# Self-attention over four images: which engine splits x and which makes the queries' parts

### What does this kernel compute?

```python
# x: (4, 256, 64, 64) float32, so n = 4096 positions of each image; CK = 32
q = jnp.einsum('oc,bcn->bon', Wq, xf) + bq[None, :, None]      # 32 x 4096
k = jnp.einsum('oc,bcn->bon', Wk, xf) + bk[None, :, None]      # 32 x 4096
v = jnp.einsum('oc,bcn->bon', Wv, xf) + bv[None, :, None]      # 256 x 4096
att = jnp.einsum('bdi,bdj->bij', q, k) / jnp.sqrt(jnp.asarray(d_k, x.dtype))
att = jax.nn.softmax(att, axis=-1)
out = gamma * jnp.einsum('bcj,bij->bci', v, att).reshape(b, c, h, w)
cat = jnp.concatenate([out, x], axis=1)
fused = jnp.einsum('oc,bchw->bohw', Wf, cat) + bf[None, :, None, None]
```

### What was edited?

For all chunks, and not for 6 and 7 alone, ScalarE copies the queries' rows of `ps_p` with their bias to `q_raw`, and GpSimd makes from it the high part, its copy and the low part of the queries. x's low part is then made by VectorE for all chunks; before it was made by GpSimd for chunks 1 to 6 of an image and by VectorE for 0 and 7.

```diff
-    LATE = CHUNKS - 2
+    LATE = 0
...
                 kq_lo(c, C)
-                if c == CHUNKS - 2:
-                    split_x(C + 1, c + 1)
                 if start:
                     setup_values()
+                split_x(C + 1, c + 1)
                 values_lo(0)
                 values_lo(1)
```

### Where does the old version spend its time?

One profiled execution on the slowest core, in us unless ns is written; L12 is line 12 of the kernel. 1 busy time (PEld: TensorE's weight loads), 2 busy tenths in 40 slices (PEclk: granted clock), 3 DMA queues, 4 the chain that ended last, 5 costly groups with the idle time before them and its releaser, 6 DMA issues.

```text
span 1961.2 us, 46458 instructions
## 1 busy us (share of the span) xinstructions
PE 1942.1 (99%) x15656; PEld 1912.5 (98%) x15656; DVE 1683.6 (86%) x2700; ACT 1710.9 (87%) x2282; POOL 1413.3 (72%) x689
## 2 busy tenths in 40 slices
PE   9999999999999999999999999999999999999998
PEld 8899999999989999999998999999999999999998
DVE  7888989887888889888688888889868898888996
ACT  7899999997789999999788999999978899999996
POOL 3778777778477787777747777877765777777775
PEclk9999999999999999999999999999999999999999
DMA  4311111110321111111032111111104111111111
GB/s 144 84 22 18 16 22 22 21 18 16 125 73 23 20 17 17 22 21 22 12 132 65 23 22 18 17 18 21 22 12 136 38 23 22 21 18 17 19 22 17
DMA packets 297816, 69.70 MB, mean 36 GB/s; under 512 B 280528, under 2 KB 281296, under 8 KB 297680
## 3 DMA queue, kind: packets, MB, share of 16 engines
q1 hardware_dynamic: 296864, 67.90, 15.9%
q10 hardware_dynamic: 816, 0.13, 0.0%
HBM read 34.41 MB, written 33.55 MB: 35 GB/s over the span
## 4 chain that ended last, share of the span: by engine, by line
PE 94%; DVE 2%; POOL 1%; issue 1%; ACT 1%; DMA 0%; SPq 0%; DVEq 0%; ACTq 0%; POOLq 0%
PE ps_o L429 74%; PE ps_s L421 11%; PE ps_o L293 3%; PE ps_p L293 3%; PE ps_s L310 1%; DVE top L675 1%; PE ps_p L328 1%; PE ps_p L324 1%; ACT raw L514 0%; POOL kq_rest L921 0%; DMA raw<-wf1T 0%; DVE top_j L680 0%; POOL queries L924 0%; DVE lo L721 0%; DVE raw L716 0%
## 5 line engine op out<-in xcount | busy, mean ns | idle before, releaser
L875 POOL TENSOR_TENSOR raw<-raw,top_m 128x1024 f32<-128x1024 f32 x508 | 1208.6, 2412 | 259.8 <-DVE top_m L710 241.9
L429 PE MATMUL ps_o<-val_hi,hi 128*128 128x258 f32 x4096 | 1003.9, 283 | 7.2 <-DVE val_lo L789 7.2
L429 PE MATMUL ps_o<-val_lo,hi 128*128 128x256 f32 x4096 | 1001.6, 281 | 0.0
L429 PEld LDWEIGHTS ps_o<-val_hi,hi 128*128 128x128 f32 x4096 | 775.4, 190 | 8.5 <-DVE val_lo L789 5.7
L429 PEld LDWEIGHTS ps_o<-val_lo,hi 128*128 128x128 f32 x4096 | 772.9, 189 | 0.0
L721 DVE TENSOR_TENSOR lo<-ps_p,hi 128x1024 fp32r<-128x1024 f32 x512 | 622.5, 1216 | 153.7 <-ACT ps_p L602 147.8
L675 DVE TENSOR_TENSOR top<-ps_s,top 128x512 f32<-128x512 f32 x960 | 658.5, 686 | 65.9 <-ACT raw L514 12.2
L595 ACT ACTIVATE hi<-raw 128x1024 fp32r<-128x1024 f32 x508 | 539.4, 1062 | 146.1 <-PE ps_o L429 133.9
L429 PE MATMUL ps_o<-val_hi,lo 128*128 128x258 f32 x4096 | 600.3, 284 | 0.7 <-DVE lo L721 0.6
L514 ACT ACTIVATE raw<-ps_s 128x512 f32<-128x512 f32 x1024 | 553.3, 592 | 30.6 <-DVE top L675 5.4
L429 PEld LDWEIGHTS ps_o<-val_hi,lo 128*128 128x128 f32 x4096 | 537.6, 190 | 1.8 <-DVE lo L721 1.3
(11 more groups left out here) (76 smaller groups left out, 1103.9 us busy)
## 6 DMA issues: line engine op xcount, KB each, us to landing
xf<-x SPq DMA_DIRECT2D x32, 512.0 KB, 3.7
conv_d<-conv_st SPq DMA_DIRECT2D x64, 256.0 KB, 2.0
result<-conv_d SPq DMA_DIRECT2D x512, 32.0 KB, 1.8
out<-result SPq DMA_DIRECT2D x510, 32.0 KB, 1.6
raw<-wf2T SPq DMA_DIRECT2D x1, 256.0 KB, 5.0
raw<-wv SPq DMA_DIRECT2D x1, 256.0 KB, 4.2
raw<-wf1T SPq DMA_DIRECT2D x1, 256.0 KB, 5.4
raw<-wkqT ACTq DMA_DIRECT2D x1, 64.0 KB, 2.5
```

The source lines that it names most:

```text
L429: last = nc.tensor.matmul(ps_o[:, i, 0:width], p[:, t % 2, jl * I + i * P:jl * I + (i + 1) * P], v[:, j, 0:width], start=opens and jl == 0 ...
L875: nc.gpsimd.tensor_tensor(raw[:, slot], raw[:, slot], top_m[:, r].unsqueeze(1).broadcast_to((P, JQ, I)), ALU.subtract).then_inc(sub_done, 1)
```

### What were the times without the change?

| what | before |
|---|---|
| time, median of 3 runs | 1962.97 us |
| time of the profiled execution; its span | 1963.01 us; 1961.2 us |
| TensorE (PE), share of the span | 99% |
| VectorE (DVE) | 86% |
| ScalarE (ACT) | 87% |
| GpSimd (POOL) | 72% |
| granted TensorE clock, of full speed | 0.998 |
| image 1: starts of the key/query products of chunks 0 to 4 | 496.82, 504.14, 511.19, 518.73, 526.27 us |
| image 1: GpSimd's subtraction L921 in chunk 6; in chunk 7 | 2.16 us; 1.28 us |

### What was expected?

TensorE was taken to bound projection and attention; new waits of 3.0 to 4.1 us for each of three images and 1.4 to 2.5 for the first sum to 10.6 to 14.7 us, giving 1975 us, range 1968.5 to 1979.5.

### Faster or slower?

The kernel now needs 0.97% more time.

The changed kernel takes 1982.70 us (median of 4 runs, 1980.34 to 1983.13) against 1963.06 us before: 1.0097 times as long, 95% interval 1.0085 to 1.011. It is 19.6 us slower; 12 us were forecast.

The account below looks back on a forecast made before the run.

Parts of the forecast that it names:

- TensorE runs without a wait before, so what the change takes off GpSimd and VectorE brings nothing: Projection: GpSimd's 2.4 us split and 1.4 us of VectorE come off, but outside TensorE's path, so nothing is gained.
- The steady loop: Chunks 2 to 5: product-to-product loop through GpSimd's queries closes in 7.7 to 7.9 us against 7.54, waiting 0.2 to 0.4 each.
- Chunk 1 waits 0.65 to 0.87 us: Chunk 1, without a second set of scores, has a period of 7.05 us, so TensorE waits 0.65 to 0.87 us.
- Chunk 2 waits 0.2 to 0.4 us: Chunk 2, counted like chunks 3 to 5: 0.2 to 0.4 us of new waiting for GpSimd's queries.
- Chunk 0 waits 1.6 us in images 1 to 3: Before chunk 0's scores: GpSimd's queries ready at about 505.2, scores start at 503.66, so 1.6 us of waiting.
- Image 0 loses 1.4 to 2.5 us: First image: its chunk 0 is hidden behind the weights, leaving a loss of 1.4 to 2.5 us.
- The rival named: Projection: subtraction never meets VectorE's split, loop closes in 7.05 us, only chunk 0's wait stays; chance of same time 0.06.

### Why was the prediction wrong?

The cause of the slowdown is the one foretold: TensorE bounds the projection, it waits for the queries of the chunk before, and these come too late when GpSimd makes them in four steps. There are two such waits: ahead of chunk 0's scores, and ahead of the key/query products of chunks 1 to 6. With both taken out, the first by giving chunk 0's queries back to VectorE and its split of x to GpSimd, the second by letting the product wait for ScalarE's copy only, the kernel took 1962.15 us, as before (1963.06); with the first alone out it took 1973.24 us, with the second alone 1972.51 us, and changed in full 1982.70 us. The mechanism was right and its size too small: 10.6 to 14.7 us were forecast, 12 as the likeliest, with a range up to 1979.5 us, and 19.6 us came. Term by term:

- **TensorE runs without a wait before, so what the change takes off GpSimd and VectorE brings nothing.** Right: with both waits gone the time is that of before, 0.9995 times (0.9985 to 1.0004). One small wait was there before, up to 0.8 us for the keys' copy in the last chunk of images 1 to 3, and the change hardly moved it (2.5 us in all before, 2.1 after).
- **The steady loop, from one key/query product to the next, closes in 7.7 to 7.9 us for 7.54.** Right in kind and a little short: 7.96 us in chunks 3 to 5 of images 1 to 3, 7.9 in image 0; the 0.13 us from GpSimd's last step to the product was no term of the sum. The subtraction kept its 2.15 us. VectorE's split did start earlier, 2.51 us after ScalarE's keys for 2.68 in chunk 6 before, but it then met GpSimd's cast, took 1.58 us for 1.46 and ended hardly sooner, so that it overlapped the subtraction no less.
- **Chunk 1 waits 0.65 to 0.87 us.** Right where the clock stayed (0.8 us in images 0 and 3), and half of what came where it fell (1.6 us in images 1 and 2).
- **Chunk 2 waits 0.2 to 0.4 us.** Too little: 0.5 to 0.8 us in images 1 to 3. In images 1 and 3, where 0.8 and 0.7 us came, the split of x began just before GpSimd's second cast or with it, and not just before the subtraction, and the cast took 1.56 and 1.70 us for 0.61, a price of 0.95 and 1.09 us for the 0.87 that the subtraction pays; with chunk 0 given back, chunk 2 of all three images met the cast and took 8.28 us, for 8.0 in the chunks behind it. Besides, GpSimd's keys' cast came 0.45 us (image 1) and 0.25 us (images 2 and 3) after ScalarE's keys ended where 0.15 is usual; what held it the trace does not say.
- **Chunk 0 waits 1.6 us in images 1 to 3.** This is the step that failed: 2.7 to 3.15 us came, 8.7 in place of 4.8 over three images. The forecast let GpSimd's four steps run there at their undisturbed lengths. But VectorE's split of x falls on the first of them, a cast, which took 1.36 us for 0.61; the start of the scores adds 0.26 us behind the last step, which was no term either. With VectorE's split cut to 64 columns, chunk 0 lost 2.0 us, and the casts took 0.61 us each. In image 2 the clock fell early enough to add 0.4 us in chunk 0 itself.
- **Left out of the sum: the clock.** A stop of 2.5 us of idle TensorE was followed by a granted clock of 0.59 over 3 us in image 1, so at 1.2 GHz for most of them; it cost 0.8 us there and as much in image 2's chunk 1. In the projections of images 1 to 3 it never fell before the change, nor with chunk 0's stop taken out; with the stop it fell in two of the three images of the profiled execution, and in two of three also when the product waited for ScalarE's copy only, where it cost 1.5 us each. It is no more than a part of the miss: the fastest of the four runs had a granted clock of 0.999 and still took 1980.34 us, 17.3 more than before.
- **Image 0 loses 1.4 to 2.5 us.** Right: 1.65 us came. Chunk 0 stands in it with -0.6 us, but that is likely scatter and no gain: chunk 0 took 10.47 us for 11.11 before, and 11.07 in the run with the product early, whose chunk 0 is the same. Without it 2.3 us would have come, in the range as well.

The rival named, that GpSimd's subtraction never meets VectorE's split of x, so that the loop closes in time, was tried in effect by cutting the split to 64 of its 1024 columns: then chunks 1 and 2 of image 1 lost under 0.1 us, as it said, but chunk 0 kept 2.0 us and the kernel stayed above the time before, at 1966.65 us.

### What carries over to other kernels?

Ask of each wait what it protects. The product needed its accumulator free, which ScalarE's copy had already seen to, but it kept waiting for the end of the work on that copy; when work moves to a slower engine behind a copy, move the wait to the copy in the same change.

When two engines are found to slow each other once, lay their steps side by side in every stage that the change touches, with all steps and not only the one that showed it: here the same split met a subtraction in most chunks and a cast in others, and the chunk with no slack was the one where it had been left out.

### What did the runs show of the hardware that was not expected?

VectorE's split of x and a step of GpSimd do not share the time of their overlap: the one that starts second waits. Timelines of GpSimd and of VectorE after the change, chunk 1 of image 1:

```profile
513.23 0.61 POOL L917 CAST queries<-queries 32x512 fp32r<-32x512 f32 x1 [0.17 <-POOL queries L914]
513.92 2.15 POOL L920 TENSOR_TENSOR kq_rest<-q_raw,queries 32x512 f32<-32x512 f32 x1
```
```profile
513.33 1.58 DVE L661 TENSOR_TENSOR lo<-xf,hi 128x1024 fp32r<-128x1024 f32 x1 [0.33 <-ACT hi L507]
```

The cast was already running when the split began: it kept its 0.61 us, and the split took 1.58 us where 1.22 is its shortest. The subtraction began inside the split, and ended 1.16 us after it (516.07 and 514.91), nearly its whole undisturbed 1.28 us. The same 1.16 us stand behind the split in chunk 6 before the change (547.91 and 546.75), and in chunk 0 the cast that began inside the split ended 0.46 us after it (504.57 and 504.11) with 0.61 us as its length alone. By this the collision's price is the part of the split that is left when GpSimd's step begins, less some 0.14 us, whatever the step: 0.75 us for 0.90 left (the cast of chunk 0), 0.87 for 0.99 (the subtraction of chunk 1), 0.95 for 1.09 (the cast of chunk 2, 1.56 us), and 1.09 for 1.23 in chunk 2 of image 3, where cast and split began together. That one holds the other off is read from these overlaps and was not tried by itself. The Trainium skill (GPSIMD Engine Reference, "Specifications") says that GpSimd shares its SBUF interfaces with VectorE and contends with its instructions that have two SBUF inputs; the trace agrees: the split reads `xf` and `hi` in SBUF, while VectorE's low part of the values, which reads PSUM and SBUF, ran wholly inside GpSimd's subtraction in chunk 1 of the run with the split cut to 64 columns (509.18 to 509.87, inside 509.13 to 510.41), and the subtraction took its 1.28 us.
